# Sixteen scatters of a group dealt out over seven slots instead of six

## The chip, the cores and the metric

The kernel runs on one core of one Trainium2 chip. The metric is device time in microseconds (us) of one execution; lower is better. Engines: PE is TensorE (its weight loads are PEld), DVE is VectorE, ACT is ScalarE, POOL is GpSimd, SP is SyncE, which only issues DMAs here.

## What is computed

The input is 16 sequences of 128 tokens, 256 wide. Two residual layers follow each other:

```
x = x + cross_attention(layernorm(x), ctx)     # 16 query heads, 4 kv heads of 128, RMS norm of q and k
x = x + moe(layernorm(x))                      # 64 experts scored, 8 chosen a token, 32 of them real
```

In the second layer each token goes to its chosen real experts (each takes up to 128 tokens), and the weighted results are summed per token. The kernel does this by copying each token's row into a table in DRAM with one row for each place of each expert, running the experts over that table, and adding the results back by token.

## The kernel before

**Work.** Sequences are taken two at a time, as a group; there are 8 groups. A group has 8 units (4 kv heads x 2 sequences). One unit is handled in one slot, so that pass i over a group has slots 0 to 7. All engines run the same sequence of slots, each in its own instruction order, and hand work to each other by semaphores. In the slot of unit U, parts of several units are done: keys, their norm and the query squares of unit U+6, scores and mask of U+3, the softmax exponent and its division of U+2, the product with v of U, the output projection of U-1. Passes -1, 0 and 1 are written out, passes 2 to 5 are one hardware loop of four rounds, and passes 6 and 7 are written out again, with a pass 8 that holds only leftovers. The attention loop ends in pass 7; then the 32 experts run, then the sums are read and the output is stored.

**The second layer's routing** of group i-1 lies in pass i: its layer norm in slots 1 and 2, its logits in slot 4, and on DVE the choice of experts in slots 5 to 7. The last DVE steps of slot 7 copy the 2 x 128 rows to `sendbuf` (line 870) and write `slot_idx` (line 873). For that copy DVE first waits on `rows_out`, that is, until all scatters of the group before have landed.

**The scatters** of that group are issued by POOL in the next pass. A group has 16 (2 sequences x 8 choices); each is one indirect DMA of 128 rows of 289 numbers, at line 1022. The table `SCATTERS` says how many are issued in which slot. In pass 8, POOL issues the last 16 from `sendbuf` and then 16 from `last_rows`, and SP waits for all of them before it loads the experts' rows.

**POOL's slot**, in its order: `norm` (line 1034, a power, for the norms of unit U+6 and of the queries one unit before), `v_l` (1041), in slot 2 or 4 a `ln_rs` (1049 and 1046), the scatters, and `prob` (1060, the softmax division of unit U+2):

```
            def slot(i, r, has):
                ...
                    pool.tensor_tensor(norm[:, (r + AHEAD_K - 1) % UPG, :], norm_arg[:, :], mhalf[:, :],
                                       ALU.pow).then_inc(norm_ready, 1)
                ...
                if r in SCATTERS and has(i - 2, NG):
                    ...
                    scatter(sendbuf, slot_idx, *SCATTERS[r])
                if has(U + AHEAD_X, NU):
                    ...
                    wait_apart(pool, rps_ready, U + AHEAD_X + 1)
                    pool.tensor_tensor(prob[n][:, :, :], prob[n][:, :, :],
```

**Who waits for POOL.** ACT's `kn` (line 630) waits for `norm`, and ACT's softmax exponents (637), `oT_h` (643) and `kT_h` (648) stand behind it. DVE's `rps` (951, the last step of its slot) waits for the exponents. PE's transposes of `prob` (395, the first step of its slot) wait for POOL's `prob` of two slots before. PE ends its slot with the transpose of `kn` (520), and this row is used below as the mark of a slot's end. On DVE a slot begins with `oT_l` (892), for which PE's output projection (479) waits.

Of the kernel before, what the change touches and what calls it, by code (L numbers as in the profile page):

```python
# [54 lines left out]
NPROB = 4  # L55
LN1_SLOT = 3

SCATTERS = {0: (0, 3), 1: (3, 5), 2: (5, 8), 3: (8, 11), 4: (11, 14), 5: (14, 16)}

ROW = H + 1 + E  # L60
NACC = 3
# [15 lines left out]
def xattn_moe_program(nc, x, ctx_in, mask, Wq, bq, Wk, bk, Wv, bv, Wo, qn_w, kn_w, w_cls, bias, w_gu, w_dn, out):  # L77
# [3 lines left out]
    with ExitStack() as stack:  # L81
# [912 lines left out]
        def _(pool):  # L994
# [24 lines left out]
            def scatter(rows, idx, n0, n1):  # L1019
                for n in range(n0, n1):  # L1020
                    bb, k = n // K, n % K
                    pool.indirect_dma_start(out=table, out_offset=bass.IndirectOffsetOnAxis(ap=idx[:, bb, k:k + 1], axis=0),  # L1022
                                            in_=rows[:, bb, :], in_offset=None, bounds_check=E * CAP - 1,
                                            oob_is_err=False).then_inc(rows_out, 16)

            def slot(i, r, has):
# [20 lines left out]
                if r == 2 and has(i - 1, NG):  # L1047
                    pool.wait_ge(ln2_arg, i)
                    pool.tensor_tensor(ln_rs[:, 1, :], ln_arg[:, 1, :], mhalf[:, 0:GS], ALU.pow).then_inc(ln2_pow, 1)
                if r in SCATTERS and has(i - 2, NG):  # L1050

                    wait_apart(pool, idx_ready, i - 1)
                    if isinstance(i, int) and i == 2:
                        pool.wait_ge(table_clear, 16)
                    scatter(sendbuf, slot_idx, *SCATTERS[r])
                if has(U + AHEAD_X, NU):
# [48 lines left out]
```

## Time and profile before

| what | value |
|---|---|
| median of 3 runs | 593.99 us (592.84, 593.99, 594.03) |
| the profiled execution: its own time | 594.29 us |
| the profiled execution: span | 592.4 us |
| mean granted TensorE clock | 0.923 |
| PE busy | 482.2 us, 81% |
| DVE busy | 439.3 us, 74% |
| ACT busy | 386.3 us, 65% |
| POOL busy | 361.0 us, 61% |

The profiled execution's own time lies 1.9 us over its span, for what lies around the span, and 0.30 us over the median of the runs. The busy shares are averages over the whole span; the attention loop fills it from the start to about 446 us, the scatters of the last two groups go on to 492 us, and the experts and the sums take the rest.

### The profile page before, as it was taken

To read this page: it belongs to the slowest core of one execution; us is meant where nothing else is said; L and a number is where in the kernel's file an instruction comes from. 1 tells how busy PE (TensorE), PEld (TensorE's weight loads), DVE (VectorE), ACT (ScalarE), POOL (GpSimd) and SP (SyncE) were. 2 spreads that over 40 slices of the span, in tenths; PEclk is the share of its full clock that TensorE was granted. 3 is DMA by queue.
4 is the path that set the end of the run, shared out by engine and by line. 5 is a ranking of instruction groups with operands and counts; after the bars stand their busy time and mean duration, and the time that the engine had idled before them with its cause. 6 is when DMAs were issued, how large, how long until landed. Compare 5 with 4: busy or idle time off the path is not lost.

```text
span 592.4 us, 13232 instructions
## 1 busy us (share of the span) xinstructions
PE 482.2 (81%) x4203; PEld 410.6 (69%) x4203; DVE 439.3 (74%) x1391; ACT 386.3 (65%) x1348; POOL 361.0 (61%) x387
## 2 busy tenths in 40 slices
PE   3898999999999999999999999999773006898700
PEld 2587898898898889889888988988642004666500
DVE  3679898989988998998899899889873301444406
ACT  3579898889898888889888888888740101333200
POOL 1244353444788488578848866885866671877720
PEclk9788999999999999999999999999997555999955
DMA  7901999200430070020002001000800002788699
GB/s 188 303 19 56 285 344 297 81 2 1 159 120 2 8 222 7 0 78 7 0 7 72 7 0 44 8 1 7 250 6 25 11 7 81 110 143 139 103 252 346
DMA packets 56592, 56.26 MB, mean 95 GB/s; under 512 B 8114, under 2 KB 50905, under 8 KB 56548
## 3 DMA queue, kind: packets, MB, share of 16 engines
q1 hardware_dynamic: 45796, 49.37, 26.8%
q0 software_dynamic: 10752, 6.35, 7.9%
q8 instruction: 22, 0.36, 0.3%
q14 instruction: 22, 0.18, 0.1%
HBM read 35.84 MB, written 36.65 MB: 122 GB/s over the span
## 4 chain that ended last, share of the span: by engine, by line
PE 30%; DVE 21%; POOL 14%; issue 14%; DMA 10%; ACT 7%; SPq 2%; DVEq 1%; POOLq 0%
PE bank L373 16%; POOL expert_rows L1022 9%; PE bank L479 5%; DMA token_sums<-q_parts 5%; PE bank L517 4%; DVE prob L913 3%; ACT prob L637 3%; POOL prob L1060 3%; DVE oT_l L892 2%; POOL norm L1034 2%; DVE nb L922 2%; DMA q_parts<-expert_rows 2%; PE bank L395 2%; DVE q_parts L938 1%; DVE pT_l L886 1%
## 5 line engine op out<-in xcount | busy, mean ns | idle before, releaser
L1022 POOL DMA_INDIRECT expert_rows<-sendbuf,slot_idx x112 | 112.6, 1005 | 36.2 <-issue 26.8
L1060 POOL TENSOR_TENSOR prob<-prob,rps 128x512 f32<-128x512 f32 x64 | 68.8, 1075 | 65.3 <-DVE rps L951 64.7
L1034 POOL TENSOR_TENSOR norm<-norm_arg,mhalf 128x5 f32<-128x5 f32 x65 | 77.0, 1185 | 46.9 <-ACT k_sq L593 27.4
L373 PE MATMUL bank<-xT_h,arena 128*128 128x256 f16 x512 | 99.9, 283 | 0.5 <-DVE xT_l L750 0.5
L637 ACT ACTIVATE prob<-prob,nb 128x128 f32<-128x128 f32 x256 | 99.3, 400 | 0.0
L517 PEld LDWEIGHTS bank<-ones,q_sq 128*128 128x128 f32 x512 | 68.2, 195 | 11.0 <-ACT q_sq L621 2.6
L913 DVE SCALAR_TENSOR_TENSOR prob<-bank,norm,mask_sb 128x128 f32<-128x128 f32 x256 | 71.6, 340 | 5.5 <-PE bank L373 5.0
L479 PE MATMUL bank<-wo_h,oT_h 128*128 128x256 f16 x256 | 70.0, 273 | 6.1 <-DVE oT_l L892 5.9
L373 PE MATMUL bank<-xT_l,arena 128*128 128x256 f16 x256 | 72.4, 283 | 0.0
L479 PE MATMUL bank<-wo_h,oT_l 128*128 128x256 f16 x256 | 69.8, 273 | 0.0
L479 PE MATMUL bank<-wo_l,oT_h 128*128 128x256 f16 x256 | 69.8, 273 | 0.0
L1078 POOL DMA_INDIRECT token_sums<-q_parts x32 | 49.6, 1550 | 26.4 <-DVE q_parts L975 12.9
L517 PE MATMUL bank<-ones,q_sq 128*128 128x1 f32 x512 | 62.3, 243 | 2.0 <-ACT q_sq L621 2.0
L964 DVE TENSOR_TENSOR prob<-prob,bank 128x128 f32<-128x128 f32 x32 | 9.2, 288 | 66.4 <-ACT prob L670 66.4
L938 DVE SCALAR_TENSOR_TENSOR q_parts<-bank,bq_s,q_parts 128x256 f16<-128x256 f32 x128 | 55.2, 472 | 4.0 <-ACT q_sq L621 4.0
L373 PEld LDWEIGHTS bank<-xT_h,arena 128*128 128x128 f16 x512 | 52.3, 102 | 8.3 <-DVE xT_l L750 0.8
L621 ACT ACTIVATE q_sq<-bank,bq_s 128x256 f32<-128x256 f32 x128 | 54.5, 491 | 0.0
L373 PE MATMUL bank<-kT_h,q_parts 128*128 128x128 f16 x512 | 54.0, 220 | 0.0
L616 ACT ACTIVATE q_parts<-bank,bq_s 128x256 f16<-128x256 f32 x128 | 53.5, 475 | 0.0
L373 PE MATMUL bank<-arena,cT_h 128*128 128x256 f16 x256 | 46.8, 278 | 5.7 <-DVE slot L846 2.0
L637 ACT ACTIVATION_READ_ACCUMULATOR prob<-prob,nb 128x1 f32 x256 | 51.2, 200 | 0.0
L892 DVE SCALAR_TENSOR_TENSOR oT_l<-bank,oT_h 128x512 f16<-128x512 f32 x64 | 43.7, 683 | 9.8 <-ACT oT_h L643 9.6
(147 smaller groups left out, 1274.5 us busy)
## 6 DMA issues: line engine op xcount, KB each, us to landing
arena<-token_sums SPq DMA_DIRECT2D x24, 256.0 KB, 7.0
expert_rows<-empty_row SPq DMA_DIRECT2D x1, 4624.0 KB, 20.5
q_parts<-expert_rows SPq DMA_DIRECT2D x32, 144.5 KB, 2.6
token_sums<-zeros SPq DMA_DIRECT2D x2, 2048.0 KB
arena<-L_ffn_w_gate_up SPq DMA_DIRECT2D x2, 1792.0 KB, 12.6
arena<-L_ffn_w_gate_up SPq DMA_DIRECT2D x2, 1280.0 KB, 19.8
xg<-x SPq DMA_DIRECT2D x8, 256.0 KB, 3.4
cg<-ctx SPq DMA_DIRECT2D x8, 256.0 KB, 3.4
```

What stands on the lines that cost most here:

```text
L373: mm = pe.matmul(out_ap, lhsT=w, rhs=m, start=(n == 0), stop=(n == len(terms) - 1))
L479: mm = pe.matmul(out_ps[:, b1 * H:(b1 + 1) * H], lhsT=o[:, h, :], rhs=w[:, g1 * HPG + h, :], start=(n == 0 and g1 == 0 and b1 == 0), stop= ...
L517: mm = pe.matmul(m1[:, col:col + 1], lhsT=q_sq[:, n, bb, :], rhs=ones[:, :], start=True, stop=True)
L616: ins = act_e.activation(qT_h[:, h, :], q_ps[rw % 2][:, n * GT:(n + 1) * GT], ACT.Identity, bias=bq_s[:, h:h + 1])
L621: ins = act_e.activation(q_sq[:, n, :, :].rearrange("p b t -> p (b t)"), q_ps[rw % 2][:, n * GT:(n + 1) * GT], ACT.Square, bias=bq_s[:, h: ...
L637: ins = act_e.activation(p_h, p_h, ACT.Exp, bias=nb[r % 2][:, h:h + 1], accum_out=psm[r % 2][:, h:h + 1])
L892: dve.scalar_tensor_tensor(oT_l[:, :, :].rearrange(flat), oT_ps[:, :], PV_DOWN, oT_h[:, :, :].rearrange(flat), ALU.mult, ALU.subtract).the ...
L913: ins = dve.scalar_tensor_tensor(prob[(r + AHEAD_S) % NPROB][:, h, :], s_ps[:, h * P:(h + 1) * P], c_q, mask_sb[:, :], ALU.mult, ALU.add)
L938: ins = dve.scalar_tensor_tensor(qT_l[:, h, :], q_ps[rw % 2][:, n * GT:(n + 1) * GT], bq_s[:, h:h + 1], qT_h[:, h, :], ALU.add, ALU.subtract)
L1022: pool.indirect_dma_start(out=table, out_offset=bass.IndirectOffsetOnAxis(ap=idx[:, bb, k:k + 1], axis=0), in_=rows[:, bb, :], in_offset=N ...
L1034: pool.tensor_tensor(norm[:, (r + AHEAD_K - 1) % UPG, :], norm_arg[:, :], mhalf[:, :], ALU.pow).then_inc(norm_ready, 1)
L1060: pool.tensor_tensor(prob[n][:, :, :], prob[n][:, :, :], rps[k][:, :].rearrange("p (h o) -> p h o", o=1).to_broadcast([P, HPG, P]), ALU.mu ...
```

## The change

One table of numbers is replaced. Each entry is a slot and the range of scatters that is issued in it.

```diff
-SCATTERS = {0: (0, 3), 1: (3, 5), 2: (5, 8), 3: (8, 11), 4: (11, 14), 5: (14, 16)}
+SCATTERS = {0: (0, 2), 1: (2, 5), 2: (5, 7), 3: (7, 10), 4: (10, 12), 5: (12, 14), 6: (14, 16)}
```

The counts by slot are 3, 2, 3, 3, 3, 2 before, and 2, 3, 2, 3, 2, 2, 2 now. The order on PE, DVE, ACT and SP does not change. On POOL it changes as follows.

In the loop, POOL from the scatters of slot 4 to the `prob` of slot 6, before:

```order
L1022 DMA expert_rows<-sendbuf,slot_idx 4096x289 x3
L1060 TENSOR_TENSOR prob<-prob,rps 128x512
L1033 REGISTER_ALU
L1034 TENSOR_TENSOR norm<-norm_arg,mhalf 128x5
L1041 TENSOR_TENSOR v_l<-kv_sb,v_h 128x128
L1022 DMA expert_rows<-sendbuf,slot_idx 4096x289 x2
L1060 TENSOR_TENSOR prob<-prob,rps 128x512
L1033 REGISTER_ALU
L1034 TENSOR_TENSOR norm<-norm_arg,mhalf 128x5
L1041 TENSOR_TENSOR v_l<-kv_sb,v_h 128x128
L1060 TENSOR_TENSOR prob<-prob,rps 128x512
```

and now:

```order
L1022 DMA expert_rows<-sendbuf,slot_idx 4096x289 x2
L1060 TENSOR_TENSOR prob<-prob,rps 128x512
L1033 REGISTER_ALU
L1034 TENSOR_TENSOR norm<-norm_arg,mhalf 128x5
L1041 TENSOR_TENSOR v_l<-kv_sb,v_h 128x128
L1022 DMA expert_rows<-sendbuf,slot_idx 4096x289 x2
L1060 TENSOR_TENSOR prob<-prob,rps 128x512
L1033 REGISTER_ALU
L1034 TENSOR_TENSOR norm<-norm_arg,mhalf 128x5
L1041 TENSOR_TENSOR v_l<-kv_sb,v_h 128x128
L1022 DMA expert_rows<-sendbuf,slot_idx 4096x289 x2
L1060 TENSOR_TENSOR prob<-prob,rps 128x512
```

One scatter less stands ahead of slot 5's `norm`, and two scatters stand in slot 6 between its `v_l` and its `prob`, where there was none.

In the loop, POOL from the scatters of slot 1 to those of slot 2, before:

```order
L1022 DMA expert_rows<-sendbuf,slot_idx 4096x289 x2
L215 REGISTER_ALU
L1060 TENSOR_TENSOR prob<-prob,rps 128x512
L1033 REGISTER_ALU
L1034 TENSOR_TENSOR norm<-norm_arg,mhalf 128x5
L1041 TENSOR_TENSOR v_l<-kv_sb,v_h 128x128
L1049 TENSOR_TENSOR ln_rs<-ln_arg,mhalf 128x2
L1022 DMA expert_rows<-sendbuf,slot_idx 4096x289 x3
```

and now:

```order
L1022 DMA expert_rows<-sendbuf,slot_idx 4096x289 x3
L215 REGISTER_ALU
L1060 TENSOR_TENSOR prob<-prob,rps 128x512
L1033 REGISTER_ALU
L1034 TENSOR_TENSOR norm<-norm_arg,mhalf 128x5
L1041 TENSOR_TENSOR v_l<-kv_sb,v_h 128x128
L1049 TENSOR_TENSOR ln_rs<-ln_arg,mhalf 128x2
L1022 DMA expert_rows<-sendbuf,slot_idx 4096x289 x2
```

Slot 2's `norm` has one scatter more just ahead of it.

In passes 7 and 8, POOL from the scatters of pass 7's slot 2 on, before:

```order
L1022 DMA expert_rows<-sendbuf,slot_idx 4096x289 x3
L1060 TENSOR_TENSOR prob<-prob,rps 128x512
L1022 DMA expert_rows<-sendbuf,slot_idx 4096x289 x3
L1060 TENSOR_TENSOR prob<-prob,rps 128x512
L1022 DMA expert_rows<-sendbuf,slot_idx 4096x289 x3
L1060 TENSOR_TENSOR prob<-prob,rps 128x512
L1022 DMA expert_rows<-sendbuf,slot_idx 4096x289 x2
L1060 TENSOR_TENSOR prob<-prob,rps 128x512
L1022 DMA expert_rows<-sendbuf,slot_idx 4096x289 x5
```

and now:

```order
L1022 DMA expert_rows<-sendbuf,slot_idx 4096x289 x2
L1060 TENSOR_TENSOR prob<-prob,rps 128x512
L1022 DMA expert_rows<-sendbuf,slot_idx 4096x289 x3
L1060 TENSOR_TENSOR prob<-prob,rps 128x512
L1022 DMA expert_rows<-sendbuf,slot_idx 4096x289 x2
L1060 TENSOR_TENSOR prob<-prob,rps 128x512
L1022 DMA expert_rows<-sendbuf,slot_idx 4096x289 x2
L1060 TENSOR_TENSOR prob<-prob,rps 128x512
L1022 DMA expert_rows<-sendbuf,slot_idx 4096x289 x7
```

The last two divisions (slots 4 and 5, for the last two units of all) come two scatters earlier; two scatters move behind the last one. The final 5 or 7 are those of slots 0 and 1 of pass 8, with slot 6 of pass 7 ahead of them now.

## Rows read from the trace of the kernel before

**Rows 1.** The page's chain by engine and scatters' group; durations by line 1022.
```profile
PE 30%; DVE 21%; POOL 14%; issue 14%; DMA 10%; ACT 7%; SPq 2%; DVEq 1%; POOLq 0%
...
L1022 POOL DMA_INDIRECT expert_rows<-sendbuf,slot_idx x112 | 112.6, 1005 | 36.2 <-issue 26.8
...
L1022 POOL DMA_INDIRECT expert_rows<-sendbuf,slot_idx x112: 969/976/1217, 153.3 to 466.9; - x112
```

**Rows 2.** Timeline of PE: slot ends, slots 5 and 0, passes 1, 2, 3, 6.
```profile
136.90 0.31 PE L520 MATMUL bank<-ident,kn 128*128 128x128 f32 x1
154.97 0.31 PE L520 MATMUL bank<-ident,kn 128*128 128x128 f32 x1
...
187.41 0.31 PE L520 MATMUL bank<-ident,kn 128*128 128x128 f32 x1
206.24 0.31 PE L520 MATMUL bank<-ident,kn 128*128 128x128 f32 x1
...
238.87 0.31 PE L520 MATMUL bank<-ident,kn 128*128 128x128 f32 x1
258.41 0.31 PE L520 MATMUL bank<-ident,kn 128*128 128x128 f32 x1
...
395.36 0.31 PE L520 MATMUL bank<-ident,kn 128*128 128x128 f32 x1
413.43 0.31 PE L520 MATMUL bank<-ident,kn 128*128 128x128 f32 x1
```

**Rows 3.** Timeline of PE in pass 3: waits in slots 7 and 0; projection in 3.
```profile
249.84 0.38 PE L373 MATMUL bank<-arena,cT_h 128*128 128x256 f16 x2 [0.67 <-DVE slot L846]
...
254.98 0.28 PE L479 MATMUL bank<-wo_h,oT_h 128*128 128x256 f16 x1 [0.30 <-DVE oT_l L892]
...
221.28 0.27 PE L479 MATMUL bank<-wo_h,oT_h 128*128 128x256 f16 x1
```

**Rows 4.** Timeline of DVE in pass 3: start of slot 3, end of slot 5.
```profile
219.60 0.69 DVE L892 SCALAR_TENSOR_TENSOR oT_l<-bank,oT_h 128x512 f16<-128x512 f32 x1
...
239.63 0.18 DVE L951 RECIPROCAL rps<-psm 128x4 f32<-128x4 f32 x1 [0.83 <-ACT prob L637]
```

**Rows 5.** Timeline of ACT in pass 3: kn of slots 2 and 5, v_h of 5.
```profile
216.60 0.44 ACT L630 ACTIVATE kn<-kv_sb,norm 128x128 f32<-128x128 f32 x1
...
236.35 0.32 ACT L624 CAST v_h<-kv_sb 128x128 f16<-128x128 f32 x1
237.66 0.40 ACT L630 ACTIVATE kn<-kv_sb,norm 128x128 f32<-128x128 f32 x1 [0.99 <-POOL norm L1034]
```

**Rows 6.** Timeline of POOL in pass 3: norm of slots 2 and 5, prob and norm of 6 and 7.
```profile
215.09 1.20 POOL L1034 TENSOR_TENSOR norm<-norm_arg,mhalf 128x5 f32<-128x5 f32 x1
...
236.43 1.20 POOL L1034 TENSOR_TENSOR norm<-norm_arg,mhalf 128x5 f32<-128x5 f32 x1
...
245.97 1.04 POOL L1060 TENSOR_TENSOR prob<-prob,rps 128x512 f32<-128x512 f32 x1 [2.70 <-DVE rps L951]
247.86 1.17 POOL L1034 TENSOR_TENSOR norm<-norm_arg,mhalf 128x5 f32<-128x5 f32 x1 [0.85 <-DVE norm_arg L897]
```

**Rows 7.** Timeline of PE, DVE and POOL, end of pass 7 and start of 8.
```profile
437.83 0.66 PE L395 MATMUL bank<-ident,prob 128*128 128x128 f32 x4 [1.88 <-POOL prob L1060]
...
439.15 0.69 DVE L886 SCALAR_TENSOR_TENSOR pT_l<-bank,pT_h 128x512 f16<-128x512 f32 x1 [1.75 <-ACT pT_h L597]
...
445.42 0.46 DVE L870 COPY sendbuf<-rowbuf 128x578 f32<-128x578 f32 x1
...
436.72 1.06 POOL L1060 TENSOR_TENSOR prob<-prob,rps 128x512 f32<-128x512 f32 x1
...
439.24 0.97 POOL L1022 DMA_INDIRECT expert_rows<-sendbuf,slot_idx  x1 [0.30 <-issue]
...
446.74 0.99 POOL L1022 DMA_INDIRECT expert_rows<-sendbuf,slot_idx  x1 [5.45 <-DVE slot_idx L873]
```

**Rows 8.** The chain of waits in order of time, after the last scatter: start, us, what.
```profile
490.25 2.10 DMA expert_rows<-q_parts,last_idx
492.37 2.21 DMA q_parts<-expert_rows
```

## Prediction

> **What bounds the kernel now.** I first read the page. The chain that ended last goes through PE for 30% of the span, DVE for 21% and POOL for 14%, and the scatters are POOL's largest group [rows 1]. So POOL counts in some stages only, and I looked for them slot by slot. One scatter occupies POOL for 1.005 us, and the idle time before it is 36.2 / 112 = 0.32 us, so a scatter moved is 1.3 us of POOL moved.
>
> Second, PE's timeline at the slot ends [rows 2]. From the end of slot 5 to the end of the next slot 0 PE takes 18.07 us in pass 1 (136.90 to 154.97), where no scatter is issued yet. The same three slots take 18.07 us in pass 6 too (395.36 to 413.43), where there are scatters. They take 19.54 us in pass 3 (238.87 to 258.41), and the same within 0.01 us in passes 4 and 5; in pass 2 they take 18.83 us. So PE loses 1.47 us in three of the loop's rounds and 0.76 us in its first, and nothing in pass 6. The losses stand in PE's rows as waits for DVE: 0.67 us for `slot` in slot 7 and 0.30 us for `oT_l` in slot 0 [rows 3].
>
> Third, why DVE is late there. DVE works without a break from slot 5's `rps` to slot 1 of the next pass, apart from waits of 0.2 us. Just before that `rps` it stood still for 0.83 us, waiting for ACT's exponents [rows 4]. ACT's exponents were late because `kn` of slot 5 had waited 0.99 us for POOL's `norm` [rows 5], and that `norm` starts at 236.43, right behind slot 4's scatters and `prob` [rows 6]. So **in the loop POOL is late at slot 5 and DVE carries that lateness to the end of the pass**. In slots 2 to 5 itself PE is the bound, and POOL costs PE nothing there.
>
> Fourth, the end. In pass 7 there are no new keys or queries, slots are short, and POOL is the bound. PE waits 1.88 us for `prob` of slot 4, and DVE, behind it, 1.75 us for `pT_h` [rows 7]. DVE's routing of that group follows in the same order up to `slot_idx`, for which POOL waits 5.45 us before it can start the last 32 scatters at 446.74 [rows 7]. From there POOL issues scatters almost without a break to 490.25, and the experts' rows are loaded when the last one has landed, 2.10 us later [rows 8]. What DVE gains ahead of `slot_idx` moves everything after it.
>
> **The change, part by part.** Nothing is added or removed: 112 scatters in slots, 16 at the end, at 1.3 us each.
>
> *Slot 4, three to two (with slot 2, three to two).* Even if the scatter taken out of slot 2 gives nothing by then, slot 5's `norm` comes 1.3 us earlier, at about 235.1. `kn` then waits no longer for it, since `norm` takes 1.2 us and ends at 236.3, while ACT is busy with `v_h` from 236.35 for 0.32 us [rows 5, 6]. `kn` gains 0.99 us, the exponents behind it the same, and DVE's 0.83 us of waiting goes [rows 4]. What is late next is DVE itself. The gain is bounded above by what PE loses, 1.47 us in three rounds and 0.76 us in one [rows 2], and by the 0.99 us of `kn`; below it could be nothing, if something else held `rps` as late. I take 0.83 us for three rounds and 0.76 us for the first, 3.25 us, because pass 6, where nothing is late at slot 5, shows PE without any loss. Passes 4 and 5 count like pass 3; pass 6 has nothing to gain.
>
> *Slot 6, none to two.* POOL stood idle for 2.70 us before slot 6's `prob` [rows 6], and arrives about 1.3 us earlier now. Two scatters are 2.6 us. They fit, and 0.85 us of idle time follows before slot 7's `norm`. Cost: 0. Without that cover the bound would be 2.6 us a pass.
>
> *Slot 0, three to two; slot 1, two to three.* Slot 1's `norm` is earlier, with no one waiting. Slot 2's `norm` starts 1.3 us later, at 216.4, and ends at 217.6; `kn` of slot 2 started at 216.60 [rows 5, 6], so it now waits about 1.0 us. This is a new wait. Behind it on ACT stand the exponents and `oT_h`; behind those on DVE `rps` and slot 3's `oT_l`, which started at 219.60 and takes 0.69 us [rows 4]. At most 1.0 us later it ends at 221.3. PE's projection of slot 3 began at 221.28 without waiting [rows 3]. So the cover is just used up: cost 0, and each 0.1 us beyond it costs 0.1 us in five passes (2 to 6). After it POOL has one scatter less in slot 2, so it is level again.
>
> *The end.* Slots 0 to 4 of pass 7 hold 14 scatters before and 12 now, so `prob` of slot 4 can come up to 2.6 us earlier than 436.72. PE's wait of 1.88 us goes, and DVE's of 1.75 us with it [rows 7]; then DVE and PE are the bound. I take 1.75 us; the bounds are 0 and 2.6 us. Two scatters now stand behind the last `prob`, so the last of the sixteen starts at about 439.24 + 1.06 + 0.2 = 440.5 and lands 2.1 us later [rows 7, 8], at 442.6. DVE's copy to `sendbuf`, which must wait for this, moves from 445.42 to 443.7. So 1 us is left. POOL's start of the last 32 moves from 446.74 to 445.0.
>
> *SP and DMA.* SP's order is untouched, and the scatters are still ahead of the same waits.
>
> **Sum.** 3.25 + 1.75 = 5.0 us. Pass 6's rows suggest slightly more than 0.83 us, since its slot 5 has no wait at all, so I round the sum to 5.2. Against the profiled execution, 594.29 - 5.2 = 589.1; it lies 0.30 us over the median of the runs, so the forecast is 588.8 us, 0.9% less.
>
> **The rivals.**
>
> *All of PE's loss goes* (chance 0.10). If DVE's start is early enough that slots 6 to 0 take 18.07 us everywhere, the loop gives 3 x 1.47 + 0.76 = 5.2 us, with 1.75 at the end 7.0 us: 587.0. For it: pass 6 shows this. Against: DVE's waits at its start are 0.83, not 1.47 us.
>
> *Only the end gains* (0.10). If `rps` in slot 5 stays late because ACT, not POOL, is the next to hold `kn`, the loop gives nothing: 592.2. Against it: `v_h` ends at 236.67, 1 us ahead of `kn` [rows 5].
>
> *Only the loop gains* (0.06). If DVE's copy to `sendbuf` waits for scatters that land late, or POOL reaches `prob` no sooner: 590.7. Against it is the 1 us left over.
>
> *Scatters in slot 6 get longer* (0.04). DVE sets the pace there, and POOL's descriptors might have to wait for DVE's instructions. The longest of 112 scatters took 1.217 us and the median 0.976 [rows 1], so twice 0.24 us, inside the 0.85 us of idle time. It would cost only if each lost as much as 0.85 us, to 1.7 - 0.85 = 0.85 us a round, four times: 592.2. The Trainium skill (SBUF — State Buffer, section "SBUF: two separate sides") speaks for this rival: it says that VectorE, in an instruction that takes both ports, locks GpSimd out of the pair they share, so that descriptors cannot be written meanwhile; the same page's 620 and 3100 ns would make, as an estimate, 5 us more of the two scatters, and the loop slower than before. The trace does not agree so far, with 1.217 us at most beside DVE work of all kinds.
>
> *Slower: the new wait in slot 2 reaches PE* (0.08). Place: `norm` of slot 2 to `oT_l` of slot 3. If POOL's 1.3 us arrive in full at PE in each of passes 2 to 6, that is 6.5 us, and if POOL is then still late at slot 5 the loop gains nothing: 593.99 + 6.5 - 1.75 = 598.7. It decides as soon as `oT_l` of slot 3 ends more than about 1.0 us later than now; it beats the gains when it ends some 2 us later. Against it: one scatter less in slot 2 brings POOL back, and `norm` was 0.3 us ahead of `kn`.
>
> *Nothing happens*, because several of these cancel: 0.04. That the scatters don't move is excluded by the order on POOL.
>
> **How the numbers follow.** The forecast's case, 587.8 to 590.0, has 0.58. With all of PE's loss (587.0) and the loop alone (590.7) it is 0.74, and a part of the two cases at 592.2 lies lower, where one of the loop's rounds still gains: so 586.8 to 591.3. A measurement of this kernel can tell about 0.2%, 1.2 us, from no change. Faster by more: 0.58 + 0.10 + 0.10 + 0.06 + 0.04 = 0.88, less a little for the cases at 592.2: 0.87. Same: 0.05. Slower: 0.08.
>
> **What would show it.** Slots 5 to 0 in passes 3 to 5 of PE take about 18.7 us instead of 19.54. `kn` of slot 5 and `rps` behind it have no wait, or under 0.2 us. `kn` of slot 2 has a new wait of about 1 us, and PE none at slot 3's projection. POOL's idle time before slot 6's `prob` is nearly gone. In pass 7 the wait of PE for `prob` of slot 4 is gone, and POOL's start of the last 32 scatters is 1.75 us nearer to the end of pass 6. The prediction is wrong if `rps` of slot 5 waits as before, if PE waits for `oT_l` in slot 3, or if the copy to `sendbuf` waits for `rows_out`.

## The result, and the profile after

The changed kernel takes 591.63 us, median of 22 runs (588.94 to 593.83), beside 593.78 us for the kernel before, also of 22 runs (591.76 to 597.56). The ratio is 0.9956, with a 95% interval of 0.9940 to 0.9972. So it is faster, as forecast, but by 2.15 us (the two medians) to 2.6 us (the ratio) and not by 5.2, and the median lies 0.3 us above the top of the predicted range.

The page's chain that ended last, by engine, and its scatters' group, to be set against [rows 1]:

```profile
PE 40%; DVE 25%; issue 12%; DMA 8%; POOL 5%; ACT 5%; SPq 2%; DVEq 1%; POOLq 0%
...
L1022 POOL DMA_INDIRECT expert_rows<-sendbuf,slot_idx x112 | 113.8, 1016 | 35.5 <-issue 29.7
```

POOL's share of the chain fell from 14% to 5% and DVE's rose from 21% to 25%. The scatters themselves are 1.016 us long, 0.011 us more than before.

PE's timeline, the transpose at each slot's end (start, us, engine, line, operation): slots 5 and 0 of passes 1 and 2, all four slots of pass 3, slots 5 and 0 of pass 6. It answers to [rows 2].

```profile
135.29 0.31 PE L520 MATMUL bank<-ident,kn 128*128 128x128 f32 x1
153.36 0.31 PE L520 MATMUL bank<-ident,kn 128*128 128x128 f32 x1
...
185.84 0.30 PE L520 MATMUL bank<-ident,kn 128*128 128x128 f32 x1
204.79 0.31 PE L520 MATMUL bank<-ident,kn 128*128 128x128 f32 x1
...
237.41 0.31 PE L520 MATMUL bank<-ident,kn 128*128 128x128 f32 x1
243.40 0.30 PE L520 MATMUL bank<-ident,kn 128*128 128x128 f32 x1
249.90 0.30 PE L520 MATMUL bank<-ident,kn 128*128 128x128 f32 x1
256.36 0.31 PE L520 MATMUL bank<-ident,kn 128*128 128x128 f32 x1
...
392.15 0.31 PE L520 MATMUL bank<-ident,kn 128*128 128x128 f32 x1
410.90 0.31 PE L520 MATMUL bank<-ident,kn 128*128 128x128 f32 x1
```

From the end of slot 5 to the end of the next slot 0, PE now takes 18.07 us in pass 1 as before, 18.95 in pass 2 (0.12 more than before), 18.95 in passes 3 to 5 (0.59 less each), and 18.75 in pass 6 (0.68 **more**). Over the loop, from slot 0 of pass 2 to slot 0 of pass 7, that is 257.54 us against 258.46: 0.92 us gained. From there to the start of the last 32 scatters it is 442.84 - 410.90 = 31.94 us against 446.74 - 413.43 = 33.31: 1.37 us gained. The two make 2.29 us, close to the 2.15 us between the medians. (The profiled spans differ by more, 587.9 and 592.4 us: 1.61 us of that lies ahead of slot 0 of pass 2, where PE's granted clock, after 10 us at the full 2.4 GHz with PE busy for 8 of them in both, was 0.57 on average from 22 to 34 us in the execution before, so mostly at the lower level of 1.2 GHz, and 0.86 in the one after; 0.54 us lies behind the last scatter.)

Why no round of passes 2 to 6 is at the 18.07 us of pass 1 stands in DVE's timeline: the addition to `den` (L830) in slot 6 and `slot_idx` (L873) in slot 7 of pass 3. First before, with pass 6's L830 as third row, then after, with the same three:

```profile
246.15 0.89 DVE L830 TENSOR_SCALAR den<-den 128x2 f32<-128x2 f32 x1 [0.16 <-DVE den L827]
253.29 1.04 DVE L873 SCALAR_TENSOR_TENSOR slot_idx<-key,far 128x16 uint32<-128x16 f32 x1
...
401.36 0.81 DVE L830 TENSOR_SCALAR den<-den 128x2 f32<-128x2 f32 x1
```

```profile
243.59 1.34 DVE L830 TENSOR_SCALAR den<-den 128x2 f32<-128x2 f32 x1 [0.16 <-DVE den L827]
251.23 1.04 DVE L873 SCALAR_TENSOR_TENSOR slot_idx<-key,far 128x16 uint32<-128x16 f32 x1
...
398.08 1.48 DVE L830 TENSOR_SCALAR den<-den 128x2 f32<-128x2 f32 x1
```

And POOL beside them, after, from slot 6's two scatters to slot 7's `prob`:

```profile
241.43 1.12 POOL L1022 DMA_INDIRECT expert_rows<-sendbuf,slot_idx  x1 [0.37 <-issue]
242.85 0.97 POOL L1022 DMA_INDIRECT expert_rows<-sendbuf,slot_idx  x1 [0.30 <-issue]
243.84 1.05 POOL L1060 TENSOR_TENSOR prob<-prob,rps 128x512 f32<-128x512 f32 x1
245.75 1.20 POOL L1034 TENSOR_TENSOR norm<-norm_arg,mhalf 128x5 f32<-128x5 f32 x1 [0.86 <-DVE norm_arg L897]
...
250.98 1.26 POOL L1060 TENSOR_TENSOR prob<-prob,rps 128x512 f32<-128x512 f32 x1 [3.62 <-DVE rps L951]
```

L830 works on 128x2 numbers and takes 0.17 us where POOL stands idle (in pass 7 before, at 442.36). Here it takes 1.34 us and ends at 244.93, 0.04 us after POOL's `prob`, which ran from 243.84 to 244.89. Before, it ended at 247.04, 0.03 us after that `prob` [rows 6]. The same in slot 7: `slot_idx` ends at 252.27, `prob` at 252.24. These are no costs of DVE's own: **the record of a DVE instruction contains the time that it is held while POOL's division runs**. The change moves two scatters in front of slot 6's division, so it starts later against L830 and holds it longer: 1.34 for 0.89 us in passes 3 to 5, 1.48 for 0.81 in pass 6, and in pass 2, where L830 started 0.04 us ahead of `prob` before, 1.35 for 0.17.

### The profile page after: what moved, and what is told of

Its sections match the earlier page's. It is cut to its first block, busy times and chain, and to the rows that moved or that the text cites. A ratio compares the mean times of both kernels' runs of the same rounds, so it can differ in the third digit from the quotient of the medians.

```text
span 587.9 us, 13236 instructions
## 1 busy us (share of the span) xinstructions
PE 476.4 (81%) x4203; PEld 407.3 (69%) x4203; DVE 445.0 (76%) x1391; ACT 386.0 (66%) x1348; POOL 362.6 (62%) x387
## 4 chain that ended last, share of the span: by engine, by line
PE 40%; DVE 25%; issue 12%; DMA 8%; POOL 5%; ACT 5%; SPq 2%; DVEq 1%; POOLq 0%
PE bank L373 22%; PE bank L479 8%; PE bank L517 5%; DVE prob L913 4%; POOL expert_rows L1022 4%; DMA token_sums<-q_parts 3%; DVE nb L922 2%; DMA q_parts<-expert_rows 2%; DVE oT_l L892 2%; PE bank L395 2%; DVE q_parts L938 2%; DVE pT_l L886 1%; DMA arena<-L_xattn_Wq 1%; PE bank L520 1%; DMA arena<-token_sums 1%
## 5 line engine op out<-in xcount | busy, mean ns | idle before, releaser
L1022 POOL DMA_INDIRECT expert_rows<-sendbuf,slot_idx x112 | 113.8, 1016 | 35.5 <-issue 29.7
L373 PE MATMUL bank<-xT_h,arena 128*128 128x256 f16 x512 | 98.1, 279 | 0.5 <-DVE xT_l L750 0.5
L517 PEld LDWEIGHTS bank<-ones,q_sq 128*128 128x128 f32 x512 | 66.7, 191 | 12.2 <-ACT q_sq L621 3.8
L517 PE MATMUL bank<-ones,q_sq 128*128 128x1 f32 x512 | 61.1, 240 | 2.7 <-ACT q_sq L621 2.7
L643 ACT ACTIVATE oT_h<-bank 128x512 f16<-128x512 f32 x64 | 37.9, 592 | 19.9 <-PE bank L373 19.7
L666 ACT COPY q_sq<-bank 128x256 f32<-128x256 f32 x32 | 11.9, 373 | 58.8 <-PE bank L531 58.5
```

Source lines behind the costliest of these rows:

```text
L373: mm = pe.matmul(out_ap, lhsT=w, rhs=m, start=(n == 0), stop=(n == len(terms) - 1))
L517: mm = pe.matmul(m1[:, col:col + 1], lhsT=q_sq[:, n, bb, :], rhs=ones[:, :], start=True, stop=True)
```

## The experiments

Theory: those holds are what ate the gain. Rivals: POOL is still late at slot 5; the two scatters of slot 6 cost by their own length; what is left is DVE's own work. Each run's result is read at the marks of rows 2: the time of PE from mark to mark. For pass 4 (passes 3 and 5 are within 0.02 us of it in the last column, except in e9 with 19.56 and 19.54), in us:

```
kernel                        5 to 6  6 to 7  7 to 0  0 to 1   5 to 0
before                          6.06    7.02    6.46    7.36    19.54
after                           5.98    6.50    6.46    7.36    18.95
e1 after, no addition           5.98    6.11    5.98    7.17    18.07
e2 before, no addition          6.05    6.11    6.13    7.36    18.29
e3 after, scatters behind prob  5.98    6.11    6.46    7.36    18.55
e4 after, rps last in 6 and 7   5.98    6.11    5.98    7.17    18.07
e5 after, three in slot 6       5.98    6.43    6.46    7.36    18.87
e6 before, 2 then 3 first       6.79    7.02    6.46    7.36    20.27
e7 before, rps last in 6 and 7  6.06    6.37    5.98    7.24    18.41
e9 before, new end              5.98    6.97    6.46    7.36    19.41
e10 after, old end              5.98    6.51    6.46    7.36    18.95
e11 after, rps last in 7        5.98    6.51    5.98    7.24    18.47
```

**e1 and e2: the addition taken out**, of the changed kernel and of the one before.

```diff
-                            dve.tensor_reduce(wz[:, :], wsel[:, :, E:NE], X_AXIS, ALU.add)
+                            routed(dve.tensor_reduce(wz[:, :], wsel[:, :, E:NE], X_AXIS, ALU.add))
...
-                        if point == 7:
-                            route_step(8)
-                            routed(dve.tensor_scalar(den[:, :], den[:, :], DEN_EPS, None, ALU.add))
```

> The changed kernel without DVE's addition at line 830 (1e-20 on the divisor of the routing weights), which this kernel leaves out; nothing else differs. Measure: PE from the end of slot 5 to the end of the next slot 0, in passes 3 to 5 (before 19.54 us, changed kernel 18.95, least seen 18.07), and in pass 6 (18.07, 18.75). Theory A, that line 830 is held until POOL's prob of slot 6 has ended, which the two scatters of slot 6 put off: the hold of 1.2 us goes, oT_l of slot 7 follows the sums directly, passes 3 to 6 take 18.07 to 18.3 us, and the time falls by 3 to 4 us against the changed kernel. Rival B, that DVE's break there is a stall of its own (an instruction fetch): the break moves to the next instruction, 18.95 and 18.75 stay. Rival C, that the new wait of kn in slot 2 keeps the gain small: 18.95 stays, with line 892 of slot 7 earlier.

e1: 587.30 us, ratio 0.9902 (0.9873 to 0.9931). With one instruction of 0.17 us less, every round is at 18.07.

> The kernel before without the same addition (left out here too). Theory A: line 830 was held for 0.7 us by prob of slot 6 in passes 3 to 5, so these go from 19.54 to about 18.9 us, pass 6 stays at 18.07 and the time falls by about 2 us against the kernel before. Rival B: 19.54 stays.

e2: 587.86 us, ratio 0.9907 (0.9878 to 0.9936), 18.29 where 18.9 was expected: more came back than the 0.72 us by which L830 was held. The table shows the rest: in e1 and e2 slot 7's hold of `slot_idx` is still there (1.04 us in each), but costs nothing in e1 and 0.15 us in e2 from slot 7 to 0, where it cost 0.48. So with slot 6's hold gone, slot 7's costs little or nothing. The time fell by 5.4 us, where about 2 us were expected.

**e3: slot 6's scatters put behind its `prob`**, so that the division starts as early as `rps` allows.

```diff
-                if r in SCATTERS and has(i - 2, NG):
+                if r in SCATTERS and has(i - 2, NG) and r != 6:
+                    scatters()
...
+                if r in SCATTERS and has(i - 2, NG) and r == 6:
+                    scatters()
```

> The changed kernel with the two scatters of slot 6 issued behind that slot's prob instead of ahead of it; counts unchanged. Theory A: prob of slot 6 starts 0.25 us after rps, 0.6 us sooner against DVE, so the hold of line 830 falls from 1.35 to about 0.75 us, passes 3 to 5 take about 18.35 us instead of 18.95, pass 6 about 18.1, time 2 to 3 us under the changed kernel, although norm of slot 7 comes later by 1 us. If the scatters themselves slow DVE by their writing (rival D), the loss moves with them and 18.95 stays.

590.04 us, ratio 0.9941 (0.9917 to 0.9965). Its DVE and its POOL in pass 3:

```profile
242.82 0.79 DVE L830 TENSOR_SCALAR den<-den 128x2 f32<-128x2 f32 x1 [0.16 <-DVE den L827]
...
249.71 1.32 DVE L870 COPY sendbuf<-rowbuf 128x578 f32<-128x578 f32 x1
250.95 0.16 DVE L873 SCALAR_TENSOR_TENSOR slot_idx<-key,far 128x16 uint32<-128x16 f32 x1
```

```profile
242.55 1.04 POOL L1062 TENSOR_TENSOR prob<-prob,rps 128x512 f32<-128x512 f32 x1 [2.27 <-DVE rps L951]
243.76 1.05 POOL L1022 DMA_INDIRECT expert_rows<-sendbuf,slot_idx  x1 [0.17 <-issue]
245.11 0.97 POOL L1022 DMA_INDIRECT expert_rows<-sendbuf,slot_idx  x1 [0.30 <-issue]
```

L830 is down to 0.79 us, and slot 6 to 7 is at 6.11, without loss. Slot 7's hold fell on another instruction, the copy to `sendbuf`, which takes 1.32 us where it takes 0.45 unheld, and 7 to 0 still loses 0.48: 18.55, 0.2 more than expected, and the time is 1.6 us under the changed kernel's median where 2 to 3 were expected. So the two scatters as such, 2.6 us of POOL, cost nothing in slot 6; in front of the division they cost 0.40 us a round. The loop from pass 2 to pass 7 took 255.29 us, 3.17 less than before. Its end is not read: PE's granted clock was 0.52 from 433.5 to 437 us there, close to its lower level of 1.2 GHz, after 3.5 us at full speed in which PE was busy for 1.50.

**e4: `rps` of slots 6 and 7 issued behind the routing steps**, so that the division starts after L830 and after `slot_idx`; **e7**: the same edit on the kernel before; **e11**: slot 7 alone.

```diff
+RPS_LAST = (6, 7)
...
-                if has(U + AHEAD_X, NU):
-                    dve.wait_ge(exp_done, U + AHEAD_X + 1)
-                    dve.reciprocal(rps[r % 2][:, :], psm[r % 2][:, :]).then_inc(rps_ready, 1)
+                def shares():
+                    if has(U + AHEAD_X, NU):
+                        dve.wait_ge(exp_done, U + AHEAD_X + 1)
+                        dve.reciprocal(rps[r % 2][:, :], psm[r % 2][:, :]).then_inc(rps_ready, 1)
+                if r not in RPS_LAST:
+                    shares()
...
+                if r in RPS_LAST:
+                    shares()
```

> The changed kernel with DVE's rps of slots 6 and 7 issued behind the routing steps of those slots (lines 826 to 830, and 866 to 873) instead of ahead of them, so that POOL's prob starts after them. Theory A: neither line 830 nor line 873 (1.04 us now) is held, passes 2 to 6 take 18.07 to 18.2 us from slot 5 to slot 0, and the time falls by 3.5 to 4.5 us against the changed kernel, to 587 to 588. Rival B: the breaks stay, no gain. If a later prob costs elsewhere, PE shows a wait for prob (line 395).

e4: 588.26 us, ratio 0.9897 (0.9863 to 0.9932); 18.07 in every round, with the whole computation and the scatters where the change put them. Two short holds of slot 6 are left and cost nothing: L831, which is L830 of the other kernels, takes 0.29 us and ends with a scatter, and the next of its kind, L838 (`fac`), takes 0.42 us and ends 0.02 us after `prob`. The part from slot 0 to 1, which the last column leaves out, is 7.17 us and no longer 7.36. In all, the loop from pass 2 to pass 7 takes 252.67 us, 4.87 less than in the changed kernel.

```profile
244.73 0.29 DVE L831 TENSOR_SCALAR den<-den 128x2 f32<-128x2 f32 x1 [0.16 <-DVE den L828]
...
245.87 0.42 DVE L838 TENSOR_SCALAR fac<-rec 128x2 f32<-128x2 f32 x1
...
251.18 0.16 DVE L874 SCALAR_TENSOR_TENSOR slot_idx<-key,far 128x16 uint32<-128x16 f32 x1
```

> The kernel before (its own table) with rps of slots 6 and 7 behind the routing steps, as in the earlier kernel that put rps last. If the holds were all that cost DVE its time there, 18.07 to 18.2 us from slot 5 to slot 0 with either table, and the new table is worth only its part in pass 7, about 1.4 us; time 588 to 590. If the lateness at slot 5 (0.83 us) still counts with the holds gone, passes 2 to 5 take 18.3 to 18.9 us.

e7: 589.75 us, ratio 0.9939 (0.9915 to 0.9963). 18.41 without the two holds. A third one came in their place: slot 6's division now holds L838 (`fac`), which takes 0.46 us instead of 0.15 and ends 0.03 us after it. So what POOL's lateness at slot 5 costs alone is at most 0.34 us a round, against the 0.99 us between before and e3, where slot 7's hold is there too. Lateness and holds draw on the same spare time.

> The changed kernel with the reciprocal of the softmax sums put behind the routing steps in slot 7 alone, so that slot 7's division comes after slot_idx, while slot 6's division still holds the addition to den. If the 0.88 us that each pass has left over the floor of 18.07 is what the two holds together pass on, either one gone frees some of it: slot 6 to slot 7 keeps its 0.5 us over 5.98, slot 7 to slot 0 falls from 6.46 to about 6.0, 18.5 us for the stretch, and some 2 us of the whole less than the changed kernel. If only slot 6's hold counts, 18.95 stays.

e11: 587.65 us, ratio 0.9900 (0.9866 to 0.9934). DVE in pass 3, and PE's marks:

```profile
243.43 1.34 DVE L831 TENSOR_SCALAR den<-den 128x2 f32<-128x2 f32 x1 [0.16 <-DVE den L828]
...
251.01 0.16 DVE L874 SCALAR_TENSOR_TENSOR slot_idx<-key,far 128x16 uint32<-128x16 f32 x1
251.09 0.16 DVE L953 RECIPROCAL rps<-psm 128x4 f32<-128x4 f32 x1
```

```profile
237.25 0.31 PE L521 MATMUL bank<-ident,kn 128*128 128x128 f32 x1
...
255.72 0.31 PE L521 MATMUL bank<-ident,kn 128*128 128x128 f32 x1
```

18.47, expected 18.5. The hold of slot 6 costs 0.40 from 6 to 7, and that of slot 7 costs 0.48 from 7 to 0 when the other stands ahead of it.

**e5: a third scatter in slot 6**, 5: (12, 13), 6: (13, 16) in the table, one run.

> The changed kernel with one scatter moved from slot 5 to slot 6: counts 2, 3, 2, 3, 2, 1, 3. Theory A (line 830 is held until prob of slot 6 ends): slot 6's prob starts about 0.8 us later against slot 5's end (slot 5's own wait for norm_arg gives 0.5 us of the 1.3 back), the hold of line 830 grows from 1.35 to 2.0 to 2.2 us, and PE from slot 5 to slot 0 goes from 18.95 to 19.6 to 19.8 us in passes 2 to 5. If what counts is only how many scatters there are in all, or a stall of DVE's own: 18.95 stays.

589.23 us. This expectation missed: 18.87, a little less than with two. DVE and POOL in pass 3:

```profile
243.57 0.23 DVE L830 TENSOR_SCALAR den<-den 128x2 f32<-128x2 f32 x1 [0.16 <-DVE den L827]
...
244.67 1.53 DVE L837 TENSOR_SCALAR fac<-rec 128x2 f32<-128x2 f32 x1
```

```profile
242.84 0.97 POOL L1022 DMA_INDIRECT expert_rows<-sendbuf,slot_idx  x1 [0.31 <-issue]
244.11 0.97 POOL L1022 DMA_INDIRECT expert_rows<-sendbuf,slot_idx  x1 [0.30 <-issue]
245.11 1.05 POOL L1060 TENSOR_TENSOR prob<-prob,rps 128x512 f32<-128x512 f32 x1
```

I had let the hold of L830 grow with the number of scatters. It doesn't: L830, started inside a scatter, was let go at that scatter's end (243.80 and 243.81), because POOL's next instruction came 0.30 us later. The hold fell on the next of its kind, L837, started inside the third scatter at 244.67; `prob` followed that scatter within 0.03 us, and L837 ended at 246.20, 0.04 after `prob`. 1.53 us instead of 0.15. In its turn L840, held 0.27 us by `v_l` in the changed kernel, was free here. The sum of the holds in the two slots is 2.3 us in both kernels, and the loss is nearly the same, 0.80 for 0.88 us.

**e6: the first two numbers of the table exchanged**, 2, 3, 3, 3, 3, 2, none in slot 6, one run.

> The kernel before with only the change in slots 0 and 1: counts 2, 3, 3, 3, 3, 2. kn of slot 2 gets its new wait of about 1 us as in the changed kernel. If that wait is free by itself, PE keeps 32.63 us from slot 0 to slot 5. But slot 2 has all three scatters here, so POOL does not get level again: of the 1.3 us, 0.5 is taken by the wait for v_h that POOL had in slot 2, and 0.8 us arrives at slot 5's norm. Theory: rps of slot 5 waits 1.6 us instead of 0.83, and slots 5 to 0 take about 20.3 us instead of 19.54 in passes 2 to 5. If lateness at slot 5 costs nothing (the rival that POOL is not in the loop's chain): 19.54.

598.14 us, slower, with 20.27 in passes 3 to 5. ACT's `kn` and DVE's `rps` of slot 5 in pass 2:

```profile
186.31 0.40 ACT L630 ACTIVATE kn<-kv_sb,norm 128x128 f32<-128x128 f32 x1 [1.52 <-POOL norm L1034]
```

```profile
188.29 0.18 DVE L951 RECIPROCAL rps<-psm 128x4 f32<-128x4 f32 x1 [1.52 <-ACT prob L637]
```

Waits of 1.52 us at both places, where the kernel before has 0.97 and 0.81 in pass 2 and 0.99 and 0.83 in pass 3 [rows 4, 5]. One scatter moved one slot later costs 4.0 us in the loop (262.48 for 258.46): POOL's lateness at slot 5 is as real as the prediction says.

**e9 and e10: the end and the loop apart.** e9 is the kernel before with the new numbers in pass 7 alone; e10 the changed kernel with the old ones there.

```diff
+                dealt = SCATTERS_7 if isinstance(i, int) and i == NG - 1 else SCATTERS
-                if r in SCATTERS and has(i - 2, NG):
+                if r in dealt and has(i - 2, NG):
```

> The kernel before with the new counts in pass 7 alone. If the gains of loop and end add up, the loop stays as before (the marks of slot 5 to the next slot 0 at 19.5 us in passes 3 to 5, 258.5 us from pass 2 to pass 7) and the stretch from pass 7's slot 0 to the last 32 scatters falls from 33.3 to 31.9 us: 592.4 us where before is 593.8. If the end's gain came only with the earlier loop, that stretch stays at 33.3 and the time at 593.8.

> The changed kernel with the counts of before in pass 7 alone. Passes 2 to 6 as in the changed kernel (18.95 us from slot 5 to the next slot 0 in passes 2 to 5, 18.76 in pass 6; 257.5 us to pass 7), the stretch to the last 32 scatters at 33.3 us again: 592.9 us. A rival in which the changed kernel's gain is all in the loop gives 591.6.

e9: 592.74 us, ratio 0.9988 (0.9966 to 1.0011); e10: 592.32, ratio 0.9973 (0.9950 to 0.9996). By time alone the two are hardly apart from no change. At the marks they are: loop 258.24 and 257.49 us, end 31.82 and 33.39. The two gains are independent of each other, and each is there without the other.

**e8: e4 with 2, 2, 2, 2, 2, 2, 4 in pass 7**, the table edit by the lines of e9.

> The kernel with the new table and rps last in slots 6 and 7, with a table of its own for pass 7: 2, 2, 2, 2, 2, 2, 4. The loop stays at 18.07 and 32.45 us. In pass 7 ln_rs comes 1.3 us sooner (DVE waits 1.55 us for it now) and prob of slots 3 and 4 stand 2.6 us sooner, so that DVE's scores (line 800) are no longer held for 1.25 us: from the end of slot 0 of pass 7 to the start of the last 32 scatters 31.74 us become 30 to 31. If the end of pass 7 is set by PE and ACT instead: 31.7 stays.

585.11 us, ratio 0.9851 (0.9827 to 0.9876): the fastest here, 6.5 us under the changed kernel's median. The end took 30.91 us. In pass 7, DVE's copy now waits for scatters, which it does neither before nor in the changed kernel:

```profile
438.05 0.46 DVE L872 COPY sendbuf<-rowbuf 128x578 f32<-128x578 f32 x1 [1.14 <-DMA expert_rows<-sendbuf,slot_idx]
```

## Why the prediction was half right

**Slot 4's relief: right in mechanism; the size came out in part by luck.** The rows of ACT and DVE in pass 3 that answer to [rows 4, 5]:

```profile
216.15 0.40 ACT L630 ACTIVATE kn<-kv_sb,norm 128x128 f32<-128x128 f32 x1 [0.87 <-POOL norm L1034]
...
234.90 0.32 ACT L624 CAST v_h<-kv_sb 128x128 f16<-128x128 f32 x1
235.09 0.43 ACT L630 ACTIVATE kn<-kv_sb,norm 128x128 f32<-128x128 f32 x1
```

```profile
237.24 0.16 DVE L951 RECIPROCAL rps<-psm 128x4 f32<-128x4 f32 x1
```

`kn` of slot 5 no longer waits, nor does `rps` (0.99 and 0.83 before). The prediction put 3.25 us on it over the loop; e3, which has the relief without the later division, gains 3.17 there. By rounds the two differ: 0.29 us in pass 2 where 0.76 was forecast, about 0.99 in each of passes 3 to 5 where 0.83 was, and 0.07 lost in pass 6. In pass 2 the earlier division holds L830 for 0.80 us, where it took 0.17 before.

**Slot 2's new wait: right.** It is 0.87 us ("about 1.0"), and PE's time from the end of slot 0 to that of slot 5 is the same as before to 0.03 us in each of passes 2 to 6 (32.63 in pass 3), so it reaches nobody. The slower rival fell with it.

**Slot 6's two scatters, "Cost: 0": the step that failed.** I looked for room on POOL and found it; 2.6 us do fit there, and slot 7's `norm` still has 0.86 us of idle time ahead of it, 0.85 as forecast. What I did not ask is who stands still while POOL runs. The division that follows them holds DVE, and they move it into L830. That takes back 257.54 - 255.29 = 2.25 us of the loop's 3.17, of which 0.4 us in each of passes 2 to 5, and 0.61 in pass 6.

**"Pass 6 has nothing to gain", and nothing to lose: wrong.** It had time to spare for holds that make L830 0.81 and `slot_idx` 1.03 us long, and none for more: L830 is 0.67 us longer now, and the round 0.68. The same rows falsify "what is late next is DVE itself" as a statement on DVE's work: of the 18.95 us, 0.88 are holds passed on to PE (e4: 18.07).

**The rival of longer scatters** came near in place and amount, at 0.04, but with the roles exchanged: it had DVE holding POOL's scatters, by their longest time, 1.217 us. The scatters are hardly longer (1.016 for 1.005 us). It was DVE's records that held the answer, 0.89 and 1.04 us for instructions on 128x2 and 128x16 numbers, and the prediction read DVE as working "without a break" through them. The Trainium skill (SBUF — State Buffer, section "SBUF: two separate sides") has it both ways: of VectorE and GpSimd, whichever takes the shared pair of ports first keeps it for its whole instruction, and the other is blocked. The traces agree with the blocking in both directions: L830 is let go 0.04 us after `prob` ends, and slot 7's `prob` takes 1.26 us instead of 1.05 where DVE's copy to `sendbuf` (250.86 to 251.31) started first. The order of the starts decides in some rows: in e3 slot 7's `prob` started 0.04 us ahead of that copy, took 1.04 us, and the copy took 1.32 instead of 0.45. In another it does not, by these two starts alone: after, L830 started 0.25 us ahead of `prob` (243.59 and 243.84), while a scatter was running, and was held all the same. The prediction weighed one half of that rule and not the other.

**The end: mechanism right, term too large**, 1.37 us measured for 1.75. DVE and POOL in pass 7:

```profile
432.02 1.75 DVE L799 TENSOR_SCALAR sc<-ex,rec 128x64 f32<-128x64 f32 x2
...
435.59 0.68 DVE L886 SCALAR_TENSOR_TENSOR pT_l<-bank,pT_h 128x512 f16<-128x512 f32 x1
436.18 1.04 DVE L819 TENSOR_TENSOR sel<-rp,bs 128x128 f32<-128x128 f32 x1
...
441.52 0.46 DVE L870 COPY sendbuf<-rowbuf 128x578 f32<-128x578 f32 x1
```

```profile
431.50 0.97 POOL L1022 DMA_INDIRECT expert_rows<-sendbuf,slot_idx  x1 [0.30 <-issue]
432.49 1.06 POOL L1060 TENSOR_TENSOR prob<-prob,rps 128x512 f32<-128x512 f32 x1
...
442.84 0.97 POOL L1022 DMA_INDIRECT expert_rows<-sendbuf,slot_idx  x1 [3.35 <-DVE slot_idx L873]
```

DVE's wait of 1.75 us ahead of `pT_l` is gone, and the copy waits for nothing, both as forecast; PE's wait for `prob` of slot 4 is 0.55 us instead of 1.88 and not gone. But a division now stands beside the scores (L799, 1.75 us for the pair of instructions). In that pass L799 and L819 were held 0.24 + 1.41 us before and 1.34 + 0.76 after, 0.45 us more, about the 0.38 that are missing; that this is the cause was argued from the rows and not tried by itself.

In sum: 3.17 - 2.25 + 1.37 = 2.29 us, where the prediction had 3.25 - 0 + 1.75, rounded up to 5.2.

## What to carry to other kernels

Before calling work on one engine free because that engine has idle time there, look at the records of the others: an instruction that takes several times what its shape takes elsewhere in the same trace (0.89 us for 128x2, elsewhere 0.17) was waiting here inside its record, and no idle time showed it. Compare the ends of such records with the ends on the other engine; here L830 ended within 0.04 us of `prob` in every pass of both kernels in which it was held, and that named the holder. Then it is not the amount of work that counts but its order: here a small reciprocal issued a few instructions later was worth more than the table of scatters (3.4 us from the changed kernel's median to e4's, against 2.2).

## What the runs showed of the hardware

Not every DVE instruction is held. Those seen held have all their operands in SBUF: additions and products (L768, L799, L830, L837, L840), a comparison (L819), the copy (L870) and `slot_idx`. Those that read a PSUM bank, the reciprocals, the reductions and L814, which strikes out the largest scores, run through beside the same division: `oT_l` (L892) started inside one nine times in the changed kernel, with 0.68 to 0.69 us as elsewhere. POOL's `v_l` holds L840 for 0.27 us; beside `norm`, L837 takes its usual 0.15 us.

A hold costs only where there is nothing to spare. In slot 2 the change made a new one of 1.15 us in five passes, and PE doesn't see it:

```profile
219.60 1.31 DVE L768 TENSOR_SCALAR tokf<-tokf 128x2 f32<-128x2 f32 x1
```

```profile
218.71 1.09 POOL L1022 DMA_INDIRECT expert_rows<-sendbuf,slot_idx  x1 [0.30 <-issue]
219.81 1.07 POOL L1060 TENSOR_TENSOR prob<-prob,rps 128x512 f32<-128x512 f32 x1
```

Before, the same line took 0.16 us there (220.40).

What a scatter does to DVE by itself stays open. L830 in e5, started 0.73 us into one, was let go at that scatter's end, and so was L768 in pass 7 of the kernel before (425.52), started 0.69 us into one, after 0.28 us; the bias addition (L804) in the changed kernel, started 0.54 and 0.67 us into one (236.64 and 236.77), took its usual 0.21 us. Shown is only that in these rows an instruction of L830's kind which started late in a scatter was held to its end, and through the division where that followed within 0.03 us.
